# Second attention in pairs of 64-row matmuls, and a bias in the middle of a mixture's sum: one change to a two-layer gated cross-attention kernel

## The chip, the cores and the metric

One core of one Trainium2 chip runs the whole kernel. The metric is the time on the device of one execution, in microseconds (us), the median of several runs.

## The reference, cut to what matters

Two layers, each a cross-attention and a mixture of experts, on x (16 samples of 56 rows of 128) with a context of 16 samples of 1500 rows of 128, all float32. The second layer's attention and the first layer's mixture are touched:

```python
# second attention: 16 heads of 8, scale 8**-0.5
q = query @ Wq + bq;  k, v = split(context @ Wkv + bkv)
scores = where(mask, -inf, einsum('bhid,bhjd->bhij', q, k) * scale)
out = einsum('bhij,bhjd->bhid', softmax(scores), v) @ Wout + bout
x = x + tanh(g) * out
# first mixture: gate logits = x @ gate_w.T + gate_b, best 2 of 8 experts, each
# relu(relu(x@w1+b1)@w2+b2)@w3+b3, weighted by the gate and summed
```

## The kernel before, in words

All 896 token rows stay on chip. Stages in order: layernorm and first attention (to about 185 us), gate and first mixture (to about 261), queries and second attention (to about 690), second mixture. Each engine has its own program (`block.sync`, `gpsimd`, `tensor`, `scalar`, `vector`), and semaphores (`wait_ge`, `then_inc`) order them; within an engine everything runs in the written order, so the order of the work around the change is written out by hand. DMAs are issued by SP's queue, but the keys' store `k12_rows` (L490) by POOL's.

**Keys and queries of the second attention.** To keep float32 accuracy with the faster fp32r operands, each key is split into a rounded part and a rest (`k12[:, 0]`, `k12[:, 1]`), each query too (`q96`). `kstack[s]` holds, for each of 4 head groups of 4 heads (32 features), three terms of 32 rows (rounded, rounded, rest), then a mask row (L96) and ones for the row of maxima (L97). `qm[s]` and `qs[s]` hold the matching queries, spread by POOL (`expand`, L521) so that each head has its own columns with zeros in the other heads' rows: `[P, HG, GH, SQ]`, 4 x 56 = 224 columns a group.

**Maxima.** `maximum` (L780): one matmul takes two heads' 112 query columns as weights and streams 512 keys over 97 rows; VectorE's `keep_max` (L1360) reduces the 512 to one value per row. 24 per sample (8 pairs of heads, 3 blocks of keys), over three banks `MB`. `turn_max` (L1365) takes the maximum of the three blocks and turns it, and `load_max` (L394) of SP writes it by four DMAs into row 97 of `qs[s]`.

**Scores.** `scores1` (L803): for a tile of 128 keys, four matmuls, one per head group, keys as weights over 128 rows, 224 query columns streamed, into one of two double banks `wide`. ScalarE's `exp1` (L1075) takes 896 columns at once. `values1` (L810) multiplies by the values, 6 small matmuls a tile in 32-column tiles, each two instructions.

**The loop.** `body1` of each engine (L828 for TensorE) goes over two samples; a sample has 6 steps of 2 tiles. A step of TensorE: two maxima of a later sample, wait for the exponential, scores of one tile, a maximum, wait until ScalarE has copied the keys or values left in the bank at the end of the last step (`k1_kept`, `v_kept`, L856 to L863), scores of the next tile, a maximum, values of two tiles, and last the keys (`keys`, L727, even steps) or values (`values`, L730, odd steps) of a later sample into `wide[slot]`. ScalarE copies them with `keep_keys` (L1079) or `keep_v` (L444) behind its two exponentials. POOL splits keys and stores them (`split_keys`, L510); SP loads them back in stacked form (`stack_keys`, L384: one DMA for the mask row, three for the terms, per block of 512 keys) and issues `load_max` ahead of the last block's.

**First mixture.** After the gate's matmuls (L681 to L684, the bias added by a matmul with a row of ones, `add_row`) VectorE works out the weights `cw`. TensorE runs the first layers of step 0, then waits for `cw`, turns it (L744), waits for the copy `cwT`, multiplies it by b3 (L749) and starts the loop over 16 half steps; VectorE copies that product as the start of the sum `acc0` (L1316) and adds the experts (L1330). In steps 1 to 14 a piece of the keys or values of samples 0 to 2 is computed early (L761). POOL fills rows 96 to 127 of both `kstack` with ones (L497) and the ones in `V` as soon as x is updated (`x_new`, L495), and then stores each early key block when `k2_kept` says so. ScalarE's early copy of sample 1's keys (L1053) waits for the store of sample 0's.

## Time and profile before

| | us |
|---|---|
| median of 3 runs | 764.71 (759.21, 764.71, 766.63) |
| the profiled execution | 760.77 |
| its span, first to last instruction | 759.1 |
| TensorE busy, of the span | 697.5 (92%) |
| TensorE weight loads | 515.1 (68%) |
| VectorE busy | 441.5 (58%) |
| ScalarE busy | 343.1 (45%) |
| POOL (GpSimd) busy | 240.7 (32%) |

Busy time says how long an engine had something running; it doesn't say what ended the waits. PE is TensorE's matmuls, PEld its weight loads, which overlap matmuls; DVE is VectorE, ACT ScalarE, SPq the DMA issues of SyncE. A float32 matmul of the program is two instructions in the profile, an fp32r one is one. L12 is line 12 of the kernel. "64*128" behind a PE row is the rows and columns of the array that it uses.

### The profile page before, as it was taken

The page shows a single profiled execution, that of the slowest core. Times are in us where ns is not written, and L with a number is a line of the kernel's source. Part 1 is how long each engine was busy: PE and PEld are TensorE (multiplying, and loading weights), DVE is VectorE, ACT ScalarE, POOL GpSimd, SP SyncE. Part 2 cuts the span into 40 slices and gives each one's busy share as a digit, 9 for nine tenths or more (in the row PEclk, how much of TensorE's full clock was granted, in tenths as well). Part 3 has the DMA queues.
Part 4 walks back from the last instruction along what each step waited for, and adds up shares of the span by engine and source line. Part 5 has one row for each costly group of instructions (what it writes and reads, how often), then busy time and mean ns, then how long its engine had stood idle before and what let it go on. Part 6 is the DMA issues. An engine that isn't in the chain of part 4 may idle for free.

```text
span 759.1 us, 16694 instructions
## 1 busy us (share of the span) xinstructions
PE 697.5 (92%) x6193; PEld 515.1 (68%) x6193; DVE 441.5 (58%) x948; ACT 343.1 (45%) x515; POOL 240.7 (32%) x209
## 2 busy tenths in 40 slices
PE   4979999898799779999999999999999999998695
PEld 3559898887566534777777777777777778554242
DVE  3465655203445669566666666666676677224877
ACT  2325554311145330555565555655566555341252
POOL 3123221001411020445465455554555550000222
PEclk9989999679599975999999999999999999996898
DMA  8627877300029601577677776777767762200000
GB/s 239 212 88 248 283 259 237 122 1 1 0 72 254 190 0 43 137 206 202 178 212 201 211 196 180 210 200 214 194 172 219 208 164 70 87 1 0 1 0 24
DMA packets 40154, 108.86 MB, mean 143 GB/s; under 512 B 6525, under 2 KB 8106, under 8 KB 40122
## 3 DMA queue, kind: packets, MB, share of 16 engines
q1 hardware_dynamic: 33210, 83.25, 41.2%
q0 software_dynamic: 6912, 25.17, 8.6%
q8 instruction: 21, 0.34, 0.2%
q14 instruction: 11, 0.09, 0.0%
HBM read 82.62 MB, written 25.72 MB: 143 GB/s over the span
## 4 chain that ended last, share of the span: by engine, by line
PE 85%; DVE 8%; DMA 2%; ACT 2%; issue 1%; SPq 1%; ACTq 0%
PE bank L813 13%; PE bank L793 12%; PE wide L806 11%; PE wide L631 7%; PE wide L732 7%; PE wide L728 7%; PE bank L673 4%; PE bank L604 3%; PE bank L617 3%; PE wide L934 3%; PE bank L800 2%; DVE mx L1363 2%; PE wide L708 2%; PE bank L700 2%; PE bank L693 2%; ACT p L1077 1%
## 5 line engine op out<-in xcount | busy, mean ns | idle before, releaser
L1363 DVE TENSOR_REDUCE mx<-bank 112x1 f32<-112x512 f32 x384 | 237.9, 683 | 109.9 <-PE bank L793 109.8
L1077 ACT ACTIVATE p<-wide 128x896 f32<-128x896 f32 x192 | 165.8, 915 | 64.6 <-PE wide L806 62.2
L793 PE MATMUL bank<-kstack,qm 97*112 97x512 f32 x384 | 164.5, 477 | 2.7 <-DVE q L1357 1.4
L806 PEld LDWEIGHTS wide<-qs,kstack 128*128 128x128 f32 x768 | 114.4, 194 | 17.4 <-ACT p L1077 3.7
L806 PE MATMUL wide<-qs,kstack 128*128 128x224 f32 x768 | 117.1, 277 | 1.6 <-ACT p L1077 1.6
L813 PE MATMUL bank<-p,V 128*32 128x168 f32 (+1 forms) x2304 | 110.6, 297 | 0.5 <-ACT p L1077 0.3
L813 PEld LDWEIGHTS bank<-p,V 128*32 128x32 f32 x2304 | 78.6, 109 | 32.1 <-issue 21.6
L793 PEld LDWEIGHTS bank<-kstack,qm 97*112 97x112 f32 x384 | 67.8, 185 | 35.0 <-issue 21.5
L515 POOL TENSOR_TENSOR k<-kf,zero 128x512 fp32r<-128x512 f32 x40 | 41.4, 1036 | 148.7 <-ACT kf L1083 148.7
L631 PE MATMUL wide<-p0T,ctxn 108*128 108x64 f32 x448 | 59.7, 296 | 4.3 <-DMA ctxn<-in_ctxn 1.9
L631 PEld LDWEIGHTS wide<-p0T,ctxn 108*128 108x128 f32 x448 | 57.4, 211 | 7.5 <-issue 7.5
L490 POOL DMA_DIRECT2D k_rows<-k x48 | 32.9, 686 | 81.6 <-DVE k L1321 56.8
L732 PE MATMUL wide<-wv,ctxT 128*128 128x128 f32 x384 | 55.0, 286 | 0.0
L474 POOL COPY qslot<-qk 128x896 f32 (+1 forms) x16 | 27.9, 1744 | 85.2 <-PE bank L617 63.1
L728 PE MATMUL wide<-ctxT,wk 128*128 128x512 f32 x96 | 53.3, 637 | 0.0
L1083 ACT ACTIVATE kf<-wide,bcol 128x512 f32<-128x512 f32 x40 | 27.5, 688 | 54.9 <-PE wide L728 54.9
L517 POOL TENSOR_TENSOR k<-kf,k 128x512 fp32r<-128x512 f32 x40 | 51.0, 1275 | 3.1
L732 PEld LDWEIGHTS wide<-wv,ctxT 128*128 128x128 f32 x384 | 46.5, 191 | 7.2 <-ACT p L1077 7.2
L448 ACT COPY V<-wide 128x512 f32<-128x512 f32 x42 | 24.8, 591 | 56.7 <-PE wide L732 56.7
L561 POOL TENSOR_TENSOR rest<-rest 128x512 f32<-128x512 f32 (+1 forms) x6 | 8.7, 1447 | 104.8 <-ACT rest L1128 104.8
L1021 ACT COPY qk<-wide 128x448 f32 (+1 forms) x32 | 30.1, 940 | 22.3 <-PE wide L631 22.3
L524 POOL TENSOR_TENSOR qm<-q,own_head 96x896 fp32r<-96x896 f32 x16 | 28.2, 1765 | 14.3 <-ACT q L1073 14.3
(173 smaller groups left out, 799.7 us busy)
## 6 DMA issues: line engine op xcount, KB each, us to landing
kstack<-k_rows SPq DMA_DIRECT2D x144, 256.0 KB
ctxT<-in_ctxT SPq DMA_DIRECT2D x32, 768.0 KB, 5.7
k_rows<-k POOLq DMA_DIRECT2D x48, 512.0 KB, 3.3
ctxn<-in_ctxn SPq DMA_DIRECT2D x16, 756.0 KB
w<-in_w SPq DMA_DIRECT2D x3, 512.0 KB
f<-in_f SPq DMA_DIRECT2D x2, 768.0 KB
kstack<-mask_rows SPq DMA_DIRECT2D x48, 8.0 KB
qs<-negmT SPq DMA_DIRECT2D x48, 1.0 KB
```

The costliest lines, as they stand in the source:

```text
L490: pool.dma_start(k12_rows[bass.ds(b, 1), :, :, cols].rearrange("o p k n -> (o p) k n"), raw(k12[:, :, cols])).then_inc(k12_stored[c], 16)
L515: nc.gpsimd.tensor_tensor(k12[:, 0, cols], kf[c][:, :], zero[:, :].to_broadcast([P, 512]), ALU.add).then_inc(kr1_done, 1)
L517: nc.gpsimd.tensor_tensor(k12[:, 1, cols], kf[c][:, :], k12[:, 0, cols].bitcast(F32), ALU.subtract).then_inc(kr2_done, 1)
L631: mm = pe.matmul(wide[s][:, half, col:col + 4 * H], ctxn[s][:, n, :], p0T[s][:, n, :, :].rearrange("p a q -> p (a q)"), start=True, stop=True)
L673: pe.matmul(dst, qk_v[:, h, (t0 + t) * P:(t0 + t + 1) * P], M[:, h, :], start=(h == 0), stop=False)
L728: pe.matmul(psum, wk1[:, :], ctxT[s][:, c * 512:(c + 1) * 512], start=True, stop=True).then_inc(k_done, 1)
L732: mm = pe.matmul(psum[:, t * P:(t + 1) * P], ctxT[s][:, (4 * c + t) * P:(4 * c + t + 1) * P], wv1[:, :], start=True, stop=True)
L793: pe.matmul(psum[0:PQ, :], q, kstack[s][0:MAX_ROW, pair // 2, c * 512:(c + 1) * 512], start=True, stop=True).then_inc(m1_done, 1)
L806: mm = pe.matmul(wide[slot][:, g // 2, (g % 2) * QCOLS:(g % 2 + 1) * QCOLS], kstack[s][:, g, t * P:(t + 1) * P], qs[s][:, g, :, :], start= ...
L813: mm = pe.matmul(PVB[row:row + 32, col:col + cnt * SQ], V[s][:, t, VH * head:VH * head + 32], p[:, head * SQ:(head + cnt) * SQ], start=(t ...
L1077: nc.scalar.activation(p1[t % 4][:, :, :], wide[slot][:, :, 0:2 * QCOLS], ACT.Exp, scale=SCALE1).then_inc(exp1_done, 1)
L1363: nc.vector.tensor_reduce(mx3[:, pair, c:c + 1], MB[m % 3][0:PQ, :], AX, ALU.max).then_inc(m1_kept, 1)
```

## The change

- **Layout.** A head group of 32 rows a term is cut in two of 16 rows (two heads each). Rows 0 to 63 of `kstack`, `qm`, `qs` hold the first two heads of each group: three terms of 16, the mask row 32, the maxima's row 33; rows 64 to 113 the other two: three terms, mask row 112, maxima 113. Queries have 2 x 56 columns a group.
- **Maxima and scores** are pairs of matmuls, one per half of the array's rows, each into its own bank: `maxima` takes two heads per matmul as before (two matmuls of 64 and 49 rows, 512 columns), `scores1` has eight matmuls of 112 columns a tile in place of four of 224. In a step a pair stands at the start and a pair behind the second scores; the single maximum between the two score groups and one of the first two go.
- **Order at the start:** the first two score tiles of sample 0 stand behind 6 of the 12 first maxima of sample 1 instead of behind all 12; the first maxima use four banks.
- **SP:** five DMAs for the terms of a key block in place of three, one for both mask rows; eight for the maxima in place of four, which wait for `qs_done` (TensorE did before). The stacked copies of biases, `own_pair`, `wo1` and `bval` are loaded in pieces: 30 small DMAs behind the first mixture's weights.
- **POOL:** clears and four weight copies (`wq1p`, `wv1p`) at the start; `expand` of half the columns; in the loop the `qs` expansion ahead of two key splits; the rests of the later queries (`late_rests`); the fills of `kstack` and `V` (now four fills of 32 rows) behind `cwT_kept` instead of `x_new`.
- **Queries:** eight banks, no waits between the matmuls; ScalarE writes the unrounded half of samples 8 to 15 too (`qf`).
- **Gate:** the bias is added by VectorE from a broadcast row instead of seven matmuls.
- **First mixture:** the sum starts with expert 0 (`tensor_scalar`), `cw` is turned behind step 0, b3's product computed behind step 1 and added there; early pieces in steps 2 to 15.

The diff, cut to its core:

```diff
+HALF = P // 2
+PART = GROWS // 2
+ONES = 2 * PART
+OTHER = HALF + 3 * PART
+MAX_ROWS = (ONES + 1, OTHER + 1)
+FIRST_EARLY = 2
+BIAS_STEP = 1
...
-    sp.dma_start(raw(kstack[s][MASK_ROW:MASK_ROW + 1, :, cols]),
+    sp.dma_start(raw(kstack[s][ONES:OTHER + 1:OTHER - ONES, :, cols]),
...
     sp.wait_ge(k12_stored[c], (b + 1) * 16)
-    for part, src in enumerate((0, 0, 1)):
+    for row, src, first, n in ((48, 0, 0, 2 * PART), (0, 0, 0, PART), (16, 1, 0, PART), (80, 0, PART, PART), (96, 1, PART, PART)):
...
 def load_max(b, s):
     sp.wait_ge(negmT_done, b + 1)
+    sp.wait_ge(qs_done, b + 1)
     for r in range(4):
         n = min(32, PQ - 32 * r)
-        sp.dma_start(raw(dst[:, :, 32 * r:32 * r + n]), negmT[32 * r:32 * r + PAIRS, 0:n]).then_inc(c_loaded[s], 16)
+        for p, row in enumerate(MAX_ROWS):
+            dst = qs[s][row:row + 1, :, :, :].rearrange("o g h q -> o g (h q)")
+            sp.dma_start(raw(dst[:, :, 32 * r:32 * r + n]), negmT[32 * r + HG * p:32 * r + HG * p + HG, 0:n]).then_inc(c_loaded[s], 16)
...
-            pool.wait_ge(x_new, 2)
+            pool.wait_ge(cwT_kept, 2)
             for s in range(SLOTS):
-                nc.gpsimd.memset(kstack[s][MASK_ROW:P, :, :].bitcast(F32), 1.0).then_inc(kones_done, 1)
+                nc.gpsimd.memset(kstack[s][ONES:HALF, :, :].bitcast(F32), 1.0).then_inc(kones_done, 1)
+                pool.wait_ge(kones_done, 2 * s + 1)
+                nc.gpsimd.memset(kstack[s][96:P, :, :].bitcast(F32), 1.0).then_inc(kones_done, 1)
...
             for t in range(NT):
-                pe.matmul(PS[6][:, t * E0:(t + 1) * E0], xT[:, t * P:(t + 1) * P], gwT[:, :], start=True, stop=False)
-                mm = add_row(PS[6][:, t * E0:(t + 1) * E0], rows[:, 2 * D:2 * D + E0], E0)
+                mm = pe.matmul(PS[6][:, t * E0:(t + 1) * E0], xT[:, t * P:(t + 1) * P], gwT[:, :], start=True, stop=True)
...
             for s in range(NS):
...
                 layer3(s)
-                if s == 0:
+                if s == BIAS_STEP - 1:
+                    turn_weights()
+                if s == BIAS_STEP:
+                    weigh_biases()
+                if s == FIRST_EARLY:
                     pe.wait_ge(b3_kept, 2)
...
-                q = qm[s][0:MAX_ROW, pair // 2, 2 * (pair % 2):2 * (pair % 2) + 2, :]
-                pe.matmul(psum[0:PQ, :], q, kstack[s][0:MAX_ROW, pair // 2, c * 512:(c + 1) * 512],
-                          start=True, stop=True).then_inc(m1_done, 1)
+                for p, part in enumerate((slice(0, HALF), slice(HALF, OTHER + 1))):
+                    psum = MB[(m + p) % 3] if first is None else PS[(first + p) % 4]
+                    pe.matmul(psum[0:PQ, :], qm[s][part, g, :, :], kstack[s][part, g, c * 512:(c + 1) * 512],
+                              start=True, stop=True).then_inc(m1_done, 1)
...
             def scores1(s, t, slot):
                 for g in range(HG):
-                    mm = pe.matmul(wide[slot][:, g // 2, (g % 2) * QCOLS:(g % 2 + 1) * QCOLS],
-                                   kstack[s][:, g, t * P:(t + 1) * P], qs[s][:, g, :, :], start=True, stop=True)
+                    for p, part in enumerate((slice(0, HALF), slice(HALF, OTHER + 2))):
+                        mm = pe.matmul(wide[slot][:, p, g * PQ:(g + 1) * PQ], kstack[s][part, g, t * P:(t + 1) * P], qs[s][part, g, :, :],
+                                       start=True, stop=True)
...
-            for m in range(FIRST_MAX):
-                maximum(1, 1, 0, m, first=NM + m)
-            pe.wait_ge(v_kept, SLOTS * KC)
-            pe.wait_ge(c_loaded[0], 64)
-            scores1(0, 0, 1)
-            scores1(0, 1, 0)
+            for m in range(0, FIRST_MAX, 2):
+                if m == FIRST_MAX // 2:
+                    pe.wait_ge(v_kept, SLOTS * KC)
+                    pe.wait_ge(qf_kept, HG)
+                    pe.wait_ge(c_loaded[0], 128)
+                    scores1(0, 0, 1)
+                    scores1(0, 1, 0)
+                maxima(1, 1, 0, m, first=NM + m)
...
                 for u in range(STEPS):
-                    next_maxima(u, (0, 1))
+                    next_maxima(u, (0,))
                     pe.wait_ge(exp1_done, b * KT + t0 + 2)
                     next_scores(t0 + 2, slot)
-                    next_maxima(u, (2,))
...
                     next_scores(t0 + 3, 1 - slot)
-                    next_maxima(u, (3,))
+                    next_maxima(u, (2,))
...
+                if s > BIAS_STEP:
+                    dve.wait_ge(b3_kept, min(s - BIAS_STEP, 2))
+                    if s < 2:
+                        ins = nc.vector.tensor_scalar(acc0[:, t0 + t, :], src, coef, None, ALU.mult)
+                if s == BIAS_STEP - 1:
+                    keep_weights()
+                if s == BIAS_STEP:
+                    add_biases()
```

## Rows read from the trace of the kernel before

**Rows 1.** Windows: busy time of each engine in three stretches, clock, DMA

```profile
core 0: us, PE busy (x) PEld busy (x) DVE busy (x) ACT busy (x) POOL busy (x), PEclk, DMA share, GB/s
190.50:207.60 17.10, 14.12 (x42) 9.78 (x43) 6.79 (x24) 2.20 (x4) 7.99 (x6) 0.50 0.00 0
...
282.70:306.60 23.90, 23.29 (x66) 12.56 (x68) 21.02 (x37) 3.60 (x4) 0.00 (x0) 0.50 0.11 34
306.60:640.00 333.40, 333.40 (x3466) 259.10 (x3458) 222.34 (x394) 197.78 (x251) 169.37 (x149) 1.00 0.71 192
```

**Rows 2.** Timeline, PE's matmuls in a loop step: start us, us, engine line op

```profile
502.81 0.60 PE L806 MATMUL wide<-qs,kstack 128*128 128x224 f32 x4
503.26 0.40 PE L793 MATMUL bank<-kstack,qm 97*112 97x512 f32 x1
503.49 0.61 PE L806 MATMUL wide<-qs,kstack 128*128 128x224 f32 x4
503.93 0.39 PE L793 MATMUL bank<-kstack,qm 97*112 97x512 f32 x1
504.26 1.15 PE L813 MATMUL bank<-p,V 128*32 128x168 f32 x24
...
507.44 0.60 PE L806 MATMUL wide<-qs,kstack 128*128 128x224 f32 x4
...
508.21 1.15 PE L813 MATMUL bank<-p,V 128*32 128x168 f32 x24
```

**Rows 3.** The same stretch: weight loads of second scores, ScalarE's copies (V, keys)

```profile
503.26 0.65 PEld L806 LDWEIGHTS wide<-qs,kstack 128*128 128x128 f32 x4
...
507.32 0.54 PEld L806 LDWEIGHTS wide<-qs,kstack 128*128 128x128 f32 x4
...
502.55 0.59 ACT L448 COPY V<-wide 128x512 f32<-128x512 f32 x1 [1.35 <-PE wide L732]
...
506.58 0.69 ACT L1083 ACTIVATE kf<-wide,bcol 128x512 f32<-128x512 f32 x1 [1.40 <-PE wide L728]
```

**Rows 4.** Timeline, PE: the head products on 64-row halves

```profile
41.71 2.06 PE L587 MATMUL wide<-wo,wv 64*128 64x128 f32 x32
```

**Rows 5.** Timeline, SP's queue: loads of key terms and of the maxima

```profile
505.09 1.30 SPq L391 DMA_DIRECT2D kstack<-k_rows  x3
506.44 2.73 SPq L400 DMA_DIRECT2D qs<-negmT  x4
```

**Rows 6.** Timeline, PE: two value groups with no keys or values between

```profile
640.30 1.15 PE L813 MATMUL bank<-p,V 128*32 128x168 f32 x24
...
643.38 1.15 PE L813 MATMUL bank<-p,V 128*32 128x168 f32 x24
```

**Rows 7.** Timeline: from the first maxima to the loop's first scores

```profile
293.89 7.22 DVE L1363 TENSOR_REDUCE mx<-bank 112x1 f32<-112x512 f32 x12
294.00 2.70 SPq L400 DMA_DIRECT2D qs<-negmT  x4
...
299.94 1.88 PE L806 MATMUL wide<-qs,kstack 128*128 128x224 f32 x8
...
302.83 1.19 PE L806 MATMUL wide<-qs,kstack 128*128 128x224 f32 x4 [0.15 <-ACT p L1077]
```

**Rows 8.** Timeline: layernorm ahead of the gate, gate, first mixture

```profile
186.64 5.21 POOL L497 MEMSET kstack<- 32x6144 f32 x1 [65.16 <-DVE x L1199]
...
188.22 4.24 DVE L1188 TENSOR_SCALAR xn<-x,mv,rstd 128x128 f32<-128x128 f32 x3
...
194.07 0.60 PE L682 MATMUL wide<-gwT,xT 128*128 128x8 f32 x2 [0.65 <-DVE xT L1193]
...
201.40 3.35 PE L693 MATMUL bank<-xT,w 128*128 128x512 f32 x4
...
217.10 1.02 PE L728 MATMUL wide<-ctxT,wk 128*128 128x512 f32 x2
...
255.03 1.02 PE L728 MATMUL wide<-ctxT,wk 128*128 128x512 f32 x2
```

**Rows 9.** The page's DMA issues: KB each, us from issue to landing

```profile
k_rows<-k POOLq DMA_DIRECT2D x48, 512.0 KB, 3.3
```

More of the change, by code:

```diff
@@ L164, in build @@
         gwT = sb("gwT", [P, E0], scope=one)
+        gate_bias = sb("gate_bias", [P, E0], scope=one)
         b12 = sb("b12", [P, 2, E0], scope=one)
@@ L361, in _ @@
                 sp.dma_start(t, a[name]).then_inc(ffn0_loaded, 16)
+            sp.wait_ge(stack_cleared, 3)
+            for row, feature in ONE_TERM:
+                sp.dma_start(bq1[row:row + PART, :, :], a["bq1"][feature:feature + PART, :].unsqueeze(1).to_broadcast([PART, 2, HG])).then_inc(stack_loaded, 16)
+                sp.dma_start(own_pair[row:row + PART, :], a["own_head"][0:PART, 0:2]).then_inc(stack_loaded, 16)
+            sp.dma_start(own_pair[ONES:ONES + 1, :], a["pick"][0:1, 0:2]).then_inc(stack_loaded, 16)
+            for n in range(2 * HG):
+                p, g = divmod(n, HG)
+                row, feature = n * PART, g * GROWS + p * PART
+                sp.dma_start(wo1[row:row + PART, :], a["wo1"][feature:feature + PART, :]).then_inc(stack_loaded, 16)
+                sp.dma_start(bval[row:row + PART, :], a["bcol"][feature:feature + PART, :]).then_inc(stack_loaded, 16)
+            sp.dma_start(gate_bias[:, :], a["rows"][:, 2 * D:2 * D + E0].to_broadcast([P, E0])).then_inc(ffn0_loaded, 16)
             def next_keys(s, b):
@@ L533, in _ @@
             expand(qm[1], 1, qm_done)
+            pool.wait_ge(qf_kept, HG)
             pool.wait_ge(q1_kept, 2 * HG)
-            pool.wait_ge(q2_kept, 2 * HG)
+            pool.wait_ge(qm_done, 2)
+            for n, rows_ in enumerate((slice(ONES, HALF), slice(HALF, HALF + PART))):
+                part = q112[rows_, :, 448:TOK]
+                nc.gpsimd.tensor_tensor(part, qf[rows_, :, :], part.bitcast(F32), ALU.subtract).then_inc(late_rests, 1)
+                pool.wait_ge(late_rests, n + 1)
             def body1(i, s, more):
@@ L731, in values @@
                 for t in range(4):
[L732 removed]
+                    mm = pe.matmul(psum[:, t * P:(t + 1) * P], ctxT[s][:, (4 * c + t) * P:(4 * c + t + 1) * P], wv1p[:, :], start=True, stop=True)
                 mm.then_inc(v_done, 1)
             NS = 2 * E0
+            pe.wait_ge(turned_weights, 4)
             pe.wait_ge(x_new, 2)
@@ L816, in values1 @@
                 mm.then_inc(pv_done, 1)
-            for m in range(NM):
-                maximum(0, 0, 0, m, first=m)
-            for m in range(FIRST_MAX):
-                maximum(1, 1, 0, m, first=NM + m)
-            pe.wait_ge(v_kept, SLOTS * KC)
-            pe.wait_ge(c_loaded[0], 64)
-            pe.wait_ge(qs_done, 1)
-            scores1(0, 0, 1)
-            scores1(0, 1, 0)
+            for m in range(0, NM, 2):
+                maxima(0, 0, 0, m, first=m)
+            for m in range(0, FIRST_MAX, 2):
[6 more added lines that the diff above has]
+                maxima(1, 1, 0, m, first=NM + m)
             def body1(i, s, more, last):
@@ L835, in next_maxima @@
                         if u < 3 and not final:
-                            maximum(b + 1, 1 - s, i + s, FIRST_MAX + 4 * u + k)
+                            maxima(b + 1, 1 - s, i + s, FIRST_MAX + 4 * u + k)
                         if u >= 3 and not last:
-                            maximum(b + SLOTS, s, i + 1, 4 * (u - 3) + k)
+                            maxima(b + SLOTS, s, i + 1, 4 * (u - 3) + k)
                 def next_scores(t, slot):
```

197 lines of the change are left out of this document (115 added, 82 removed).

## The prediction

> **What bounds the kernel now.** I read the stages by windows first. From 306.6 to 640 us, the two-sample loop of the second attention, TensorE has no idle time and its clock is granted in full; in two earlier stretches it runs at the half level, 1.2 GHz: 190.5 to 207.6 (gate and start of the first mixture) and 282.7 to 306.6 (first maxima) [rows 1]. Then the timeline of one loop step (6 per sample). A step has 2 maxima, 4 scores, 1 maximum, 4 scores, 1 maximum, 24 value instructions, then either keys of a later sample (call it a K step) or values of one (a V step). The pieces, by the distance from start to start: a maximum 0.23 us (503.26 to 503.49), four scores 0.45 (502.81 to 503.26), the last maximum with the change to 32-column tiles 0.32, so about 0.09 for the change [rows 2]. From one value group to the next it is 3.95 us for K (504.26 to 508.21) and 3.98 for V.
>
> The waits decide more than the busy share. The second score group of a step writes the bank from which ScalarE still copies the keys or values that TensorE left at the end of the previous step. After V, that copy runs from 502.55 to 503.14 and the weights of the second group are loaded at 503.26, 0.12 later: nearly at once. After K, the copy ends at 507.27 and the weights load at 507.32: here TensorE already waits for it [rows 3]. So a loop that looks bound by TensorE alone is, at this point, tied to TensorE, then ScalarE, then TensorE.
>
> **Change, part 1: maxima and scores on halves.** A pair of 64-row matmuls is new for these operands. The trace has the form once, in the head products: 32 instructions of 64x128 (16 pairs, weights of 128 columns) at full clock. The group lasts 2.06; less its last instruction 1.78 lie between 16 pair starts, 0.12 each, with the change into this mode in the first of them, so 0.11 without it [rows 4]. The full-array scores now take 0.45/4 = 0.11. Both loads of a pair lie beside each other, but a load of 128 columns sets the pace, not the 224 streamed columns; halving them to 112 saves nothing. So scores: 0 (bounds: -0.05 per pair if the load were no limit; +0.11 if loads of two halves came one after the other). I take 0, the row nearest in form. Maxima stream 512 columns, so a pair takes 0.23 to 0.24 in place of 0.46: a step loses 0.46 of TensorE work, and all of it ahead of the copy's wait: before the wait stood three maxima (0.69), now one pair (0.23); behind it one maximum, now one pair.
>
> That is the point: nothing after the wait gets shorter, and the wait comes no sooner, since the copy starts when TensorE has left the keys or values. K: the second group starts where it starts today, gain 0. V: the weights can load at 503.14 + 0.05 = 503.19; with no matmul in front the first matmul follows 0.12 behind (as after K, 507.32 to 507.44), at 503.31 in place of 503.49: gain 0.17 to 0.18 [rows 2, 3]. There are 3 V steps in each of 14 samples: 42 x 0.175 = 7.3 us. Four steps have neither K nor V (distance 3.08 us [rows 6]); there 0.46 goes, less a little for ScalarE's two exponentials, 0.4 each: 1.7. Loop: -9.0 us. Bounds: 0 (pairs slower) and -0.46 in all of 88 steps, -40.
>
> The Trainium skill, "TensorEngine Tiling (Array Packing)", Key Properties, says that changing the tiling mode drains the engine, and speaks against this change: full array, halves and 32 columns are three modes where there were two. By it there is one more change per step, from keys or values to a pair. At 0.09 each by the row above that would be 88 x 0.09 = 8 us, all the loop's gain, if it were exposed; it stands ahead of the copy's wait, where by my sum 0.2 (V) to 0.3 (K) is idle, so I take 0.
>
> SP issues 27 DMAs per sample in place of 17. Behind tile 7's scores come five key DMAs (0.435 each by 1.30/3) for three, then eight for the maxima (0.68 by 2.73/4) for four [rows 5]. Today the fourth is issued at 508.5; then the eighth at 506.44 + 0.87 + 7 x 0.68 = 512.1. The sample's last step wants it at about 514.2 (its first scores: three steps behind 502.81, less the V gain and the maxima ahead). Data follow some 1.3 behind issue when the queue is empty, so 513.4: hidden, with 0.8 to spare. If the smaller DMAs cost as much as L387's, it is late by up to 1 us a sample. POOL's two expansions halve (hidden); queue order on POOL is looser.
>
> **Part 2: start of the second attention.** The first 24 reductions are paced by VectorE at 0.60 each (7.22/12) and stay. The first maximum row goes out in eight DMAs: the last is issued at 294.0 + 7 x 0.675 = 298.7, landed about 300.1; the scores started at 299.94 [rows 7], so they start 0.2 later. But six maxima of sample 1 now stand behind them. VectorE idles from 297.5 (six reductions behind 293.89). The scores take 8 x 0.21 at half clock, a pair 0.43 and its way out 0.2, so its next reduction starts at 302.6. The pair that opens the loop waits for five of these reductions (3.1 us), so it goes at 305.8, and the next scores start at 306.4, not 302.83: 3.6 late. Their exponentials are done by then, which gives 0.6 back: +3.0 us at half clock. Bounds +1 and +6. The queries: ScalarE's and VectorE's extra pieces against four waits less, -0.2.
>
> **Part 3: first mixture.** (a) POOL's 5.21 us memset starts with the second half of the layernorm, and VectorE's three xn instructions take 4.24 us where 0.86 is usual: it is held until the memset ends. The memsets now come later: -3.4. (b) The gate loses 14 of 28 small instructions of 0.262 each (194.07 to 201.40 over 28): -3.7; VectorE adds one 0.25 step. (c) TensorE no longer stands still for the gate weights: today come the first layers (201.4), the gate weights turned, the biases (14 small matmuls), then the loop with its first early piece at 217.10; twelve pieces on it is 255.03, 3.16 a step, 2.3 of it layers and 0.85 the piece [rows 8]. After: first layers from 194.4 at half clock; the clock rises about as long after dense work begins as today (201.4 to 207.6), near 200.8; then layer3(0) ends 202.3, weights turned 203.1, layers of s=1 205.3, biases 206.8, layers of s=2 209.2, the first piece. Against 217.10 that is 7.9, and one more step of layers (2.3) is behind it: -10.2 with (a) and (b) in it. (d) Given back: four memsets (20.8 + 2.2) now start at 204.8 and hold POOL to 227.8. Its first store of keys is issued only then and lands 3.3 later [rows 9], 231.1; the keys of sample 1 are computed from 209.2 + 6 x 3.16 = 228.2 and may be kept from 229.2 but for this: 1.9 late, of which 0.7 is slack: +1.3. (e) The last piece now stands behind the last layer: +0.15. Together -8.7. Bounds: -3 (clock stays at half longer; reductions held by memsets) and -12.
>
> The 30 small DMAs on SP at the start (0.43 each, 13 us behind 26.9 us) end before SP's next step at 47.9: 0. POOL's four copies of weights, some 2 us, lie ahead of work wanted at 46 us: 0. Reordered heads, other banks: 0.
>
> **Sum.** -9.0 + 3.0 - 0.2 - 8.7 = -14.9 against the profiled execution, 760.8 us (span 759.1): 745.9. The median of the three runs was 764.7 (759.2 to 766.6), 4 above it; I put the new median 2 above my sum: 748.
>
> **Rivals.** One: TensorE alone sets the loop, the copy's wait is met in time. For it: 100% busy. Against it: 0.05 us from copy's end to load after K. Loop -40: 760.8 - 40 + 3 - 8.9 = 715. Chance 0.04. Two, slower than before: loads of two halves take turns for these operands. Place: the four pairs behind the copy's wait, +0.11 each, and what the first four overrun, 0.05: 92 x 0.49 = +45; 760.8 + 45 + 3 - 8.9 = 800. It turns the sign from 0.15 per pair on. Against it: 0.11 to 0.12 a pair in the head products. Chance 0.05. Three: the maxima's DMAs are late at the last step, 0.3 to 1 us in 14 samples, +4 to +14: 750 to 760, centre 755. Chance 0.13. Four: the mixture gives its gain back by POOL's long memsets (held VectorE, stores late) and half clock, -3 in place of -8.7: 752 to 754. Chance 0.15. Forecast: 0.63.
>
> So faster by over 1% (under 757.1; 1% is about what a measurement of this kernel tells): 0.63 + 0.04 + 0.09 + 0.13, less for what I have not seen, 0.80; within 1% 0.13; slower 0.07. Range 738 to 761: term bounds -40 and +45 are left out as unlikely, rivals three and four are in.
>
> **What would show it.** Right: value group to value group 3.95 after K and 3.81 after V; weights of the second score group loading 0.05 behind the copy's end in both; TensorE idle 0.2 to 0.4 us ahead of it; pairs of scores every 0.11; no xn of 4 us; first early piece near 209 us; first scores near 291 (300.1 less 9) and the loop's first keys 3 us later relative to them. Wrong: K steps shorter than 3.9; score pairs at 0.15 or more; a wait for the maxima's load in the sample's last step; a longer stall than 1.3 at the second sample's first keys.

## The result, and the profile of the changed kernel

The changed kernel takes 758.4 us (median of 20 runs) against 764.4 us for the kernel before on the same chip; ratio 0.9933, 95% interval 0.9905 to 0.9961. It is faster, by 6 us instead of the 17 that the forecast of 748 meant. All ratios here are to the kernel before, and they leave out executions in a slower state of the chip (over 1.5% above the fastest of the same kernel), so they differ a little from the quotient of two medians.

| | before | after |
|---|---|---|
| profiled execution, us | 760.8 | 762.1 |
| its span, us | 759.1 | 760.4 |
| TensorE busy | 697.5 (92%) | 675.6 (89%) |
| hardware DMA queue (q1), share of 16 engines | 41.2% | 48.4% |
| its bytes, MB | 83.25 | 83.66 |

The two spans say the opposite of the medians. So I cut each trace at five events: the first update of x behind the first attention (x1), the last update of x behind the first mixture, the first reduction of maxima, the first and the last value group. The table gives x1 and the distances between the events in us; queries are the stage up to the first reduction, rest is what follows the last value group:

```
kernel                      x1     mixture  queries  start   loop    rest
before                      173.5  91.1     14.5     26.6    368.8   84.7
after                       178.3  89.5     14.8     29.5    365.0   83.4
16-row loads (e1)           172.3  90.7     16.0     26.6    377.3   84.7
two-group loads (e12)       173.3  92.3     14.8     26.6    368.8   87.1
four maxima DMAs (e2)       175.0  88.3     14.8     27.1    361.1   83.7
context first (e3)          177.5  81.9     14.8     29.5    363.8   87.1
two banks (e4)              177.2  87.2     14.7     29.5    362.3   84.6
early fills (e5)            176.9  91.8     14.8     29.5    367.1   87.1
old start (e6)              178.1  89.6     14.8     26.4    366.9   83.5
wider loads (e7)            169.8  93.9     14.8     29.5    368.7   84.7
combined (e8)               171.0  86.2     14.8     27.1    361.8   84.6
mixture mended (e9)         174.6  79.7     14.8     29.5    364.0   86.9
best, two engines (e10)     174.0  79.4     14.7     25.5    362.8   87.1
best, one engine (e11)      184.7  79.3     14.8     25.5    362.1   85.4
```

From "after" down, but for e1 and e12, all kernels have the same code up to x1, and x1 still lies between 169.8 and 184.7. Up to 185 us TensorE waits 6.6 us for contexts from DRAM (`ctxn`) in the profile after and 1.9 in the one before. So the 4.8 us by which the profiled after is behind at x1 lie within the spread of one and the same code, and can't be put down to the change. The stages behind it differ by -1.6 +0.3 +2.9 -3.8 -1.3 = -3.5; the medians of the whole differ by -6. I compare stages from here on.

The table also says how much one profile of a stage is worth. Kernels with the same code in a stage differ: the loop of after, e3, e5 and e9 took 363.8 to 367.1, the mixture of after, e2, e4 and e6 87.2 to 89.6 and that of before, e1 and e12 90.7 to 92.3, and the rest 84.7 to 87.1 in before, e1 and e12. So the -1.3 in the rest is not shown to come from the change, and a difference of 3 us in the loop between two single profiles isn't shown either, unless waits or steps explain it. The start is steadier (26.6 three times, 29.5 six times).

**The loop** went as forecast in the step. The timeline of two steps of the changed kernel, the first behind values, the second behind keys (start us, us, engine line operation; the pieces of rows 2 and 3):

```profile
515.29 0.48 PE L853 MATMUL bank<-kstack,qm 64*112 64x512 f32 x2
515.39 1.18 PEld L867 LDWEIGHTS wide<-qs,kstack 64*128 64x128 f32 x16
515.40 0.59 ACT L477 COPY V<-wide 128x512 f32<-128x512 f32 x1 [1.42 <-PE wide L782]
515.61 1.08 PE L867 MATMUL wide<-qs,kstack 64*128 64x112 f32 x16
...
515.81 2.55 DVE L1450 TENSOR_REDUCE mx<-bank 112x1 f32<-112x512 f32 x4 [1.30 <-PE bank L853]
...
516.55 0.48 PE L853 MATMUL bank<-kstack,qm 64*112 64x512 f32 x2
...
516.97 1.15 PE L874 MATMUL bank<-p,V 128*32 128x168 f32 x24
...
518.05 1.13 PE L778 MATMUL wide<-ctxT,wk 128*128 128x512 f32 x2
...
519.21 0.69 ACT L1147 ACTIVATE kf<-wide,bcol 128x512 f32<-128x512 f32 x1 [1.28 <-PE wide L778]
...
519.42 1.18 PE L867 MATMUL wide<-qs,kstack 64*128 64x112 f32 x16
```

From value group to value group it is 3.84 us behind V and 3.92 or 3.84 behind K, before 3.98 and 3.95. The weights of the second score group load 0.05 us behind the end of ScalarE's copy in both (515.99 and 516.04 behind V), as forecast. An undisturbed sample takes 23.13 in place of 23.79: 14 times 0.66 is 9.2; the forecast had 7.3 in these steps and 9.0 with the four bare ones. The pairs of scores start 0.11 apart. But most samples are not undisturbed. The view of waits between 330 and 600 us names DMAs, which in the kernel before it doesn't:

```profile
PE bank L853 <- DMA kstack<-k_rows: 2.7, 6, 1.1
...
PEld wide L867 <- DMA qs<-negmT: 1.6, 2, 1.1
...
PE wide L867 <- DMA qs<-negmT: 0.9, 2, 0.8
```

(us in total, times, longest. PE and PEld wait for the same load, so the last two rows are not to be added: both show the wait that ends at 332.04, 1.06 by the weight load and 0.75 by the matmul.) And windows of the loop, before and after, show the DMA engines busier for the same traffic; the last two columns are their share and GB/s:

```profile
330.00:600.00 270.00, 270.00 (x2806) 209.32 (x2804) 179.24 (x318) 161.32 (x205) 141.22 (x125) 1.00 0.74 203
```

```profile
335.00:600.00 265.00, 261.64 (x3331) 190.33 (x3330) 183.09 (x318) 160.87 (x204) 121.55 (x124) 1.00 0.90 206
```

**The start** costs what was forecast: +2.9. TensorE waits 4.2 us for the last of the maxima's eight DMAs, VectorE 5.1 behind it, at a granted clock of 0.52 from 282.6 to 314.4:

```profile
297.49 4.98 SPq L429 DMA_DIRECT2D qs<-negmT  x8
...
303.61 1.96 PE L867 MATMUL wide<-qs,kstack 64*128 64x112 f32 x16 [4.16 <-DMA qs<-negmT]
...
306.09 3.68 DVE L1450 TENSOR_REDUCE mx<-bank 112x1 f32<-112x512 f32 x6 [5.07 <-PE bank L853]
```

**The first mixture** begins as forecast and better. xn takes 0.86, the gate 14 instructions, and the first early piece starts 21.3 us behind the second update of x (212.06 less 190.77) in place of 31.1, with one more step of layers (2.3) behind it: -12.1, forecast -10.2. The rest of the stage has one step of layers less and yet takes 8.3 us more, so 10.5 are lost again. The gate's rows, then POOL's stores, SP's queue and TensorE's early pieces of keys:

```profile
193.03 0.86 DVE L1252 TENSOR_SCALAR xn<-x,mv,rstd 128x128 f32<-128x128 f32 x3
...
195.14 3.15 PE L733 MATMUL wide<-gwT,xT 128*128 128x8 f32 x14 [0.65 <-DVE xT L1257]
```

```profile
230.33 2.24 POOL L535 DMA_DIRECT2D k_rows<-k  x3 [0.35 <-POOL V L548]
```

```profile
233.72 3.31 SPq L418 DMA_DIRECT2D kstack<-k_rows  x5
...
237.78 3.72 SPq L418 DMA_DIRECT2D kstack<-k_rows  x5
...
242.22 2.43 SPq L418 DMA_DIRECT2D kstack<-k_rows  x5
244.69 0.42 SPq L439 DMA_DIRECT2D ctxT<-in_ctxT  x1
```

```profile
235.31 1.12 PE L778 MATMUL wide<-ctxT,wk 128*128 128x512 f32 x2 [1.09 <-DVE k L1396]
257.01 2.07 PE L778 MATMUL wide<-ctxT,wk 128*128 128x512 f32 x2 [6.36 <-DMA ctxT<-in_ctxT]
260.65 2.08 PE L778 MATMUL wide<-ctxT,wk 128*128 128x512 f32 x2 [0.28 <-DVE k L1396]
```

Read it as a chain, from the bottom: TensorE stands 6.4 us for the third sample's context and comes back at half clock (the same matmuls take 2.07 instead of 1.02). That load was issued at 244.69, because on SP's queue it stands behind 15 loads of stacked keys; these wait for POOL's stores, and POOL issued the first three at 230.33, behind its four fills. The small wait of 1.09 at 235.31 is the one that the forecast had. In the kernel before, the load was issued at 234.08 and nobody waited for it.

### The profile page after: what moved, and what is told of

It is laid out like the page before. It is cut to its first block, busy times and chain, and to the rows that moved or that the text cites. A ratio compares the mean times of both kernels' runs of the same rounds, so it can differ in the third digit from the quotient of the medians.

```text
span 760.4 us, 18435 instructions
## 1 busy us (share of the span) xinstructions
PE 675.6 (89%) x6947; PEld 484.6 (64%) x6947; DVE 442.5 (58%) x949; ACT 345.2 (45%) x519; POOL 231.2 (30%) x217
## 3 DMA queue, kind: packets, MB, share of 16 engines
q1 hardware_dynamic: 35612, 83.66, 48.4%
q0 software_dynamic: 6912, 25.17, 9.2%
## 4 chain that ended last, share of the span: by engine, by line
PE 61%; DMA 15%; DVE 8%; SPq 7%; POOL 3%; ACT 3%; issue 3%; ACTq 0%; DVEq 0%; POOLq 0%
PE bank L874 10%; PE wide L867 10%; PE bank L853 7%; DMA ctxn<-in_ctxn 6%; PE wide L682 6%; PE wide L782 5%; PE wide L778 5%; PE bank L724 4%; DMA kstack<-k_rows 4%; SPq L418 3%; PE wide L995 3%; SPq L429 2%; DVE mx L1450 2%; PE bank L860 2%; PE bank L655 2%
## 5 line engine op out<-in xcount | busy, mean ns | idle before, releaser
L1450 DVE TENSOR_REDUCE mx<-bank 112x1 f32<-112x512 f32 x384 | 244.5, 685 | 109.8 <-PE bank L853 108.9
L867 PEld LDWEIGHTS wide<-qs,kstack 50*128 50x128 f32 (+1 forms) x1536 | 108.1, 190 | 18.7 <-issue 6.6
L867 PE MATMUL wide<-qs,kstack 64*128 64x112 f32 (+1 forms) x1536 | 110.0, 274 | 7.8 <-DMA qs<-negmT 5.8
L853 PE MATMUL bank<-kstack,qm 64*112 64x512 f32 (+1 forms) x384 | 96.0, 497 | 13.7 <-DVE mx L1450 8.6
L853 PEld LDWEIGHTS bank<-kstack,qm 64*112 64x112 f32 (+1 forms) x384 | 35.1, 179 | 59.6 <-DVE mx L1450 36.9
L778 PE MATMUL wide<-ctxT,wk 128*128 128x512 f32 x96 | 55.6, 662 | 7.7 <-DMA ctxT<-in_ctxT 6.4
L782 PE MATMUL wide<-wv1p,ctxT 128*128 128x128 f32 x384 | 55.0, 286 | 0.0
L782 PEld LDWEIGHTS wide<-wv1p,ctxT 128*128 128x128 f32 x384 | 46.5, 191 | 7.2 <-ACT p L1141 6.5
L542 POOL MEMSET kstack<- 32x6144 f32 x2 | 10.4, 5210 | 81.3 <-DVE cwT L1383 81.2
```

Source lines behind the costliest of these rows:

```text
L778: pe.matmul(psum, wk1[:, :], ctxT[s][:, c * 512:(c + 1) * 512], start=True, stop=True).then_inc(k_done, 1)
L782: mm = pe.matmul(psum[:, t * P:(t + 1) * P], ctxT[s][:, (4 * c + t) * P:(4 * c + t + 1) * P], wv1p[:, :], start=True, stop=True)
L853: pe.matmul(psum[0:PQ, :], qm[s][part, g, :, :], kstack[s][part, g, c * 512:(c + 1) * 512], start=True, stop=True).then_inc(m1_done, 1)
L867: mm = pe.matmul(wide[slot][:, p, g * PQ:(g + 1) * PQ], kstack[s][part, g, t * P:(t + 1) * P], qs[s][part, g, :, :], start=True, stop=True)
L1450: nc.vector.tensor_reduce(mx3[:, HG * p + g, c:c + 1], psum[0:PQ, :], AX, ALU.max).then_inc(m1_kept, 1)
```

## The experiments

**e1 and e12: is it the 16-row loads?** The changed kernel's key blocks come by one DMA of 32 rows and four of 16, before by three of 32. Both runs take the kernel before, and cut each of its three DMAs in two: by rows (e1) or by head groups (e12). Both have six DMAs of 128 KB in pieces of 2 KB.

```diff
 # e1
-    sp.dma_start(raw(kstack[s][part * GROWS:(part + 1) * GROWS, :, cols]), ...)
+    for first in (0, GROWS // 2):
+        sp.dma_start(raw(kstack[s][part * GROWS + first:part * GROWS + first + GROWS // 2, :, cols]), ...)
 # e12
+    for g in (0, HG // 2):
+        sp.dma_start(raw(kstack[s][part * GROWS:(part + 1) * GROWS, g:g + HG // 2, cols]), ...)
```

> The kernel before, whose three DMAs of 32 rows per key block are cut into six of 16 rows; nothing else. Theory A (small row counts keep the DMA engines longer, and that is where the loop's late key loads of the changed kernel come from): the DMA share in the loop rises from 0.74 to 0.85 or more at the same GB/s, some samples wait 1 to 3 us for kstack, and the time rises by 1 to 6 us. Theory B (the eight DMAs of the maxima do it): the share stays within 0.02 of 0.74 and the time within 1 us.

> The control for the first run: the kernel before with six key DMAs per block again (same number, same 128 KB, same 2 KB pieces), but each of 32 rows and two head groups instead of 16 rows and four. Theory (the number of rows a DMA writes sets how long it keeps the DMA engines): DMA share in the loop 0.74 to 0.78, first to last value group within 2 us of 368.8, ratio to before 0.998 to 1.003. Rival (the number of DMAs, or their issue on SP's queue, does it): share 0.9 or more and the loop near 377 as with 16 rows, ratio 1.005 to 1.01. The Trainium skill, page SBUF, State Buffer, section on the DMA port swizzle, states 104 GB/s for 16 partitions and 189 for 32; by it the theory would hold.

e1: ratio 1.0072 (1.0035 to 1.0109), the loop 377.3 in place of 368.8. e12: ratio 0.9994 (0.9951 to 1.0037), the loop 368.8. The same window of both:

```profile
330.00:600.00 270.00, 265.52 (x2735) 203.19 (x2734) 175.26 (x311) 157.33 (x200) 136.59 (x121) 1.00 0.93 195
```

```profile
330.00:600.00 270.00, 270.00 (x2795) 209.33 (x2794) 179.31 (x318) 161.06 (x206) 140.50 (x126) 1.00 0.71 201
```

The share is 0.93 with 16 rows and 0.71 with 32, at the same number and size of DMAs, and the hardware queue's share of the whole is 50.8% against 39.7% at 83.26 MB both. So theory A holds, with a larger effect than the 1 to 6 us expected, and the pair is what shows it: not SP's issues, not the packets (35514 in both), but the rows that one DMA writes. The Trainium skill, "SBUF — State Buffer", section "Door 1: The DMA port swizzle", says that a DMA's speed goes by how many of the memory's 16 DMA ports its partitions reach, four for partitions 0 to 15 and eight for 0 to 31; the direction agrees with these two runs, and its figures, 104 and 189 GB/s for one transfer of 1 MiB alone, no run here shows.

**e2: four DMAs for the maxima.**

```diff
-    for p, row in enumerate(MAX_ROWS):
-        dst = qs[s][row:row + 1, :, :, :]...
-        sp.dma_start(..., negmT[32 * r + HG * p:32 * r + HG * p + HG, 0:n])
+    dst = qs[s][MAX_ROWS[0]:MAX_ROWS[1] + 1:MAX_ROWS[1] - MAX_ROWS[0], :, :, :]...
+    sp.dma_start(..., negmT[32 * r:32 * r + PAIRS, 0:n])
```

> The changed kernel with the row of maxima written by four DMAs (two destination rows each) in place of eight. Theory: SP's queue is free 2.4 us earlier in each sample and at the start; the 4.2 us wait for qs at the start shrinks to 1.5 or less, the waits for qs in the loop (3.3 us in two samples) go, those for kstack stay: 3 to 5 us less than the changed kernel, ratio to before 0.987 to 0.990. Rival: the small DMAs are cheap and the wait is set by VectorE's transposition: ratio stays 0.993.

Ratio 0.9857 (0.9803 to 0.9911). Near what was expected: the wait at the start is 1.8 (1.5 or less was expected), the start 27.1 (-2.4), the loop 361.1 (-3.9; e11, with the same four DMAs, has 362.1). Between 330 and 600 us no wait for qs is left, and of those for kstack 1.6 of 2.7 us stay:

```profile
292.96 2.62 SPq L428 DMA_DIRECT2D qs<-negmT  x4
...
296.69 1.96 PE L866 MATMUL wide<-qs,kstack 64*128 64x112 f32 x16 [1.77 <-DMA qs<-negmT]
```

```profile
PE bank L852 <- DMA kstack<-k_rows: 1.6, 5, 0.5
```

**e3: the context load ahead on SP's queue.**

```diff
 sp.wait_ge(mask_stored, 16)
+sp.wait_ge(v_done, KC)
+sp.dma_start(ctxT[0][:, :], a["ctxT"][SLOTS]).then_inc(ctxT_loaded[0], 16)
 for s in range(SLOTS):
     ...
-    if s == 0:
-        sp.wait_ge(v_done, KC)
-        sp.dma_start(ctxT[0][:, :], a["ctxT"][SLOTS]).then_inc(ctxT_loaded[0], 16)
```

> The changed kernel with the load of the third sample's context issued ahead of the first two samples' stacked key loads in SP's queue, in place of behind the first sample's. Theory (the mixture's gain was eaten by this load, which stands on SP behind loads that wait for POOL's late stores): TensorE's 6.4 us wait at the third sample's first keys goes and the half clock behind it, the mixture takes 66 us from the update of x to the next in place of 73.4: ratio to before 0.983 to 0.985. Rival (the stall only moves to the first maxima, whose stacked keys come later): mixture shorter, the queries to the first reduction longer by as much, ratio 0.990 or more.

Ratio 0.9795 (0.9703 to 0.9887, four runs). The 6.4 us wait and the half clock behind it are gone; what is left is 2.0 and 0.9 for the keys' copies. The mixture takes 81.9, 7.6 less, and the queries' stage is no longer for it (14.8): the stall was not moved. From the second update of x to the first behind the mixture, as the expectation counts it, it is 65.8 us.

**e5: POOL's fills early again.**

```diff
-            pool.wait_ge(cwT_kept, 2)
+            pool.wait_ge(x_new, 2)
```

> The changed kernel with POOL's fills of kstack and V started again as soon as x is updated. Theory (late stores, then a queue behind them, took the mixture's gain): VectorE's xn is held again by the memset (about 4.2 us in place of 0.86, +3.4), but the stores leave on time, so the 1.1 us wait for them and the 6.4 us wait for the third sample's context go: from the first update of x to the end of the mixture about 84.5 us, against 89.5 in the changed kernel and 81.9 with the context load moved. Rival (the order of SP's queue alone makes the stall, whatever POOL does): 91 us or more, the stall still there.

The stall goes, as the theory says: the stores leave one by one (225.98, 228.66, 231.90) and the context's load at 241.1 is in time. But the stage takes 91.8 (one run), neither the 84.5 of the theory nor with the stall of the rival, because the fills now hold VectorE for longer than I put in:

```profile
190.01 5.21 POOL L542 MEMSET kstack<- 32x6144 f32 x1 [66.73 <-DVE x L1263]
...
191.59 9.02 DVE L1252 TENSOR_SCALAR xn<-x,mv,rstd 128x128 f32<-128x128 f32 x3
...
207.18 4.77 DVE L1359 COPY left<-probs 128x56 f32<-128x56 f32 x1
```

Four fills, not two: xn is held over two of them (9.02) and a copy of 56 elements of the gate over another (4.77 where such steps take 0.2). The two rows hold 8.2 and 4.6 us over their usual time, and the stage is 12.1 longer than in e9 below (79.7), where the fills are late and nothing waits long behind them. So with four fills, starting them early costs some 12 us; the forecast's 3.4 was for the two fills of the kernel before. The Trainium skill, "SBUF — State Buffer", section "Who interferes with whom", has copies and tensor_scalar among the VectorE operations that can want the port pair shared with GpSimd, of which one blocks the other for a whole instruction; both held rows are of these kinds, while the subtractions and reductions beside them took 0.21 to 0.22.

**e9: the fills cut in two,** with e3's edit: the first sample's fills, its three stores, then the second's.

```diff
-            for n in range(SLOTS * KC + 2):
-                pool.wait_ge(k2_kept, n + 1)
-                store_keys(n // KC, n % KC)
+                for n in range(s * KC, (s + 1) * KC + 2 * s):
+                    pool.wait_ge(k2_kept, n + 1)
+                    store_keys(n // KC, n % KC)
```

> The changed kernel with the third sample's context load ahead of the stacked loads, and POOL's fills cut in two: the first sample's buffers, then the stores of its keys, then the second sample's buffers. Theory (what is left of the mixture's loss, 2 to 3 us, is the wait of the second sample's keys for the first sample's stores): that wait goes and the stage takes 79 to 80 us, against 81.9 with the context load alone; ratio to before 0.979 to 0.983. Rival (the fills now held back make the second sample's stacked loads and so the first maxima late, or hold VectorE at a worse place): 82 or more, or the queries' stage over 15.

Ratio 0.9812 (0.9779 to 0.9846). The mixture takes 79.7, and one wait of 0.9 is left. Against before's 91.1 the stage gives 11.4: this is what the change's own edits bring when nothing but that wait is late behind them.

**e6: all 12 first maxima ahead of the scores.**

```diff
-                if m == FIRST_MAX // 2:
-                    ...
-                    scores1(0, 0, 1)
-                    scores1(0, 1, 0)
                 maxima(1, 1, 0, m, first=NM + m)
+            scores1(0, 0, 1)
+            scores1(0, 1, 0)
```

> The changed kernel with the first two score tiles behind all 12 first maxima of the second sample, as before, in place of behind 6 of them. Theory (six maxima behind the scores delay the pair that opens the loop by their reductions at half clock): from the first reduction to the first value group 26.6 to 27.2 us in place of 29.46. Rival (the eight DMAs of the maxima set the start, whatever the order): 29 or more.

The start takes 26.4, 3.1 less, and the scores start at the same distance from the first reduction as in the changed kernel (21.0 us; 303.48), so what follows them is shorter. The order and the DMAs don't simply add: with eight DMAs the new order costs 3.1 (29.5 against 26.4), with four 1.6 (e2's 27.1 against e11's 25.5); and the eight cost 2.4 with the new order and 0.9 with the old. The loop behind it was 1.9 longer in this one profile, and 1.0 longer in e11 than in e2; both lie within the spread of equal code, so whether some of it is paid back stays open.

**e4: does the copy bind the steps?** Keys and values of the loop go half into each bank of a pair, ScalarE copies one half, VectorE the other.

```diff
-    nc.scalar.activation(kf[c][:, :], psum, ACT.Identity, bias=...)
+    nc.scalar.activation(kf[c][:, 0:256], psum[:, 0, 0:256], ACT.Identity, bias=...)
 # VectorE
+    nc.vector.tensor_scalar(kf[c][:, 256:512], psum[:, 1, 0:256], bcol[:, 0:1], None, ALU.add)
```

> The changed kernel with keys and values of the loop written half to each bank of a pair and copied by two engines at once, ScalarE one bank, VectorE the other. Theory (every K and V step is bound by the copy's end, with idle TensorE time of 0.1 to 0.25 us ahead of it): steps go from 3.92 to about 3.70 after K and 3.84 to about 3.70 after V, loop 10 to 17 us shorter, ratio 0.972 to 0.982, if the DMAs keep up. Rival 1 (the steps are bound by TensorE): steps as before, ratio 0.993. Rival 2 (the loop's DMAs are the next limit): steps shorten, but waits for kstack and qs grow from 5.8 us to 10 or more, ratio 0.985 to 0.99.

Ratio 0.9959 (0.9909 to 1.001). The gain of the theory doesn't come: the last copy ends 1.62 behind the start of the values in place of 1.78 and the step still takes 3.84 or 3.85. K comes down to 3.82, in other steps 3.89. A V step of this kernel:

```profile
531.63 1.15 PE L894 MATMUL bank<-p,V 128*32 128x168 f32 x24
...
532.70 1.16 PE L803 MATMUL wide<-wv1p,ctxT 128*128 128x128 f32 x8
533.79 0.48 PE L873 MATMUL bank<-kstack,qm 64*112 64x512 f32 x2
...
533.90 0.37 ACT L486 COPY V<-wide 128x256 f32<-128x256 f32 x1 [1.37 <-PE wide L803]
533.90 0.42 DVE L486 COPY V<-wide 128x256 f32<-128x256 f32 x1 [0.88 <-PE wide L803]
534.11 1.00 PE L887 MATMUL wide<-qs,kstack 64*128 64x112 f32 x16
534.31 1.95 DVE L1475 TENSOR_REDUCE mx<-bank 112x1 f32<-112x512 f32 x3
...
535.05 0.49 PE L873 MATMUL bank<-kstack,qm 64*112 64x512 f32 x2
...
535.47 0.81 PE L894 MATMUL bank<-p,V 128*32 128x168 f32 x18
```

From start to start: value group 1.07, the values V 1.09, the first pair of maxima 0.32, scores 0.94, the last pair 0.42: 3.84. I had put 0.23 and 0.32 for the two pairs. The view of waits shows none in this step, yet there is one, between the scores and the last pair. The last of the 16 score matmuls starts at 534.83 and the pair at 535.05, 0.21 behind; where nothing holds the pair (most K steps of the changed kernel) it is 0.11. What ends it is VectorE: the first of its three reductions runs from 534.31 to 535.00, and the pair starts 0.05 behind its end. The maxima have three banks, and the kernel lets a pair start only when the first maximum of the pair before is reduced:

```python
pe.wait_ge(m1_kept, b * NM + (m - 1))
```

It is so in all 40 V steps between 325 and 640 us, and in 36 of 38 K steps, at 0.05 to 0.06 each time, whatever the copy does. A pair held in this way also stands 0.41 ahead of the values in place of 0.37, so about 0.15 of a V step is this wait (an estimate: 0.63 less 0.48 for the last pair's two distances), and TensorE's own work would be near 3.69, the 3.70 of the theory. So the edit did free the time of the copy, and a limit that neither the theory nor a rival named took it. In the changed kernel both limits lie together in a V step: the second score weights load 0.05 behind the copy, and the last pair starts 0.05 behind the reduction (516.55 behind 516.50) in 40 of 40, only 0.02 later than the scores would have allowed. Its K steps are bound by the copy alone. No run gives the maxima a fourth bank, so what the loop takes without this wait is not measured.

**e7: wider loads, by another layout in DRAM.** Two DMAs of 32 rows and two of 16; the store takes two DMAs.

```diff
-    "k12_rows", (B, P, 2, SKP)
+    "k12_rows", (B, 2 * HG, 2, PART, SKP)
-    for row, src, first, n in ((48, 0, 0, 2 * PART), (0, 0, 0, PART), (16, 1, 0, PART), (80, ...), (96, ...)):
+    for row, half, n in ((0, 0, 2), (80, 1, 2), (48, 0, 1), (64, 1, 1)):
```

> The changed kernel with the keys' rows in DRAM laid out by half and term, so that a block comes back by two DMAs of 32 rows and two of 16, in place of one of 32 and four of 16; the store takes two DMAs. Theory (each 16-row DMA keeps the DMA engines longer for its bytes): DMA share in the loop falls from 0.90 to 0.80 to 0.84, the waits for kstack shrink to less than 1 us in all, first to last value group 362 to 363 us in place of 365. Rival (what costs is the number of DMAs or of packets, and the store's second DMA adds one back): share 0.88 or more, loop as it was.

Ratio 1.0036 (0.9968 to 1.0105), a miss. The loads did what the theory said, the hardware queue's share of the whole fell from 48.4% to 41.1%. But the store is now 13824 packets in place of 6912, and the software queue that writes it rose from 9.2% to 14.3%; so the share in the loop fell to 0.85 only. The waits for kstack fell to 1.7, but the loop takes 368.7: now the maxima's row is late, the weight loads wait for it 7.4 us in place of 1.6, the matmuls 3.7 in place of 0.9.

```profile
PEld wide L868 <- DMA qs<-negmT: 7.4, 11, 1.1
PE wide L868 <- DMA qs<-negmT: 3.7, 8, 0.7
PE bank L854 <- DMA kstack<-k_rows: 1.7, 4, 0.7
```

A store now holds POOL for 1.21 us instead of 0.68, and the expansion of qs, for which SP waits before it sends the maxima (`qs_done`), stands behind it. But that is not what makes them late: in each sample of the loop the expansion ended before VectorE had turned the maxima (532.20 and 532.63 in one), and SP sent them at 533.64, right behind its loads of keys. They are late on their way: by the landings in the traces the last of the eight arrives 3.2 to 3.8 us behind its issue in 12 of 13 samples of the loop, in the changed kernel 1.6 to 2.7 in 12 of 13. What slows them there, the store's packets or the wider loads ahead of them, no run separates. In the mixture the backlog of stores is six DMAs in place of three, and TensorE waits 4.2 us for it instead of 1.1.

**e8: four edits together** (e2, e3, e4, e7), with the expectation written without e7's result.

> All four edits that promise something on the changed kernel: context load ahead, four DMAs for the maxima, wider key DMAs, keys and values over two banks with copies by two engines. By the stages measured one by one: mixture -7.6, start -2.4, loop -3.9 (maxima), -2.7 (banks) and -1 to -2 (wider DMAs): 17 to 19 us less than the changed kernel, ratio to before 0.968 to 0.973. If the edits of the loop overlap (all act on the same waits): ratio 0.973 to 0.978.

Ratio 0.9854 (0.9801 to 0.9906): less than expected. The mixture takes 86.2 instead of 81.9, with a wait of 5.1 for the stores, which is e7's edit. A sum over stages holds only for edits whose own effect has been measured.

**e10 and e11: the version that beats both.** e2, e6 and e9 together, in e10 with e4's two engines, in e11 without.

> The mended mixture, four DMAs for the maxima, all 12 first maxima ahead of the scores, and the copies of keys and values over two banks by two engines. By stages: mixture 79 to 80 (changed kernel 89.5), start 26.4 (29.5), loop 359 to 361 (365): 17 us less than the changed kernel, ratio to before 0.968 to 0.973. Rival (the two engines' copies take VectorE's time from the reductions and the gain of the loop is the four DMAs' alone): the same time as the run without them, within 1 us.

> As the run before, with ScalarE alone copying keys and values. If the copy binds only some K steps (0.03 to 0.1 us in 40 of them), the loop is 1.5 to 2.5 us longer than in the run before; if it binds none, the same; if it bound every K and V step, 10 or more.

e10: 744.4 us (median of 6), ratio to before 0.9709 (0.9669 to 0.9749). e11: 745.7 us, 0.9771 (0.9741 to 0.9801). Both beat both kernels. The loops, 362.8 and 362.1, differ by less than loops of equal code do, and the totals' intervals touch: the two engines' copies are not shown to be worth anything, which fits the wait for VectorE in e4. The rest is in the mixture (79.4) and the start (25.5).

## Why the prediction was wrong in size, by its own steps

**The loop, -9.0: step right, sum wrong.** "42 x 0.175 = 7.3 us" was 42 x 0.14 = 5.9; K, put at 0, gave 0.03 to 0.11; together 0.66 a sample in place of 0.53. The bare steps went from 3.08 to 2.90 and 2.76 where no DMA was late, less than the 0.43 forecast for each. The reading that nothing behind the copy's wait gets shorter was right for the kernel before. That V would stay bound there alone (3.81) was not: the path of a step also goes from the first pair of maxima to VectorE's reduction and back to the last pair, and e4 shows that this path holds 3.84 by itself. The forecast has no term for it. The other failed term of the sum is "a pair takes 0.23 to 0.24": it is 0.32 ahead of scores, and ahead of the values, where 0.32 was put, 0.37, or 0.41 when VectorE has held it.

The failed sentence is "hidden, with 0.8 to spare", on SP's queue. I counted issues and lateness behind them, and put the arrival 1.3 behind the last issue. No row shows 1.3: by the landings in the trace of the kernel before it was 1.6 with an empty queue and 1.9 to 3.1 in the loop. In the changed kernel, where a sample did wait, the last of the eight was issued at 563.23 and the scores started at 566.63, 3.4 behind. Rival three had the maxima's DMAs late and was right in part (two samples between 330 and 600 us, 1.6 us of the loads' waits; e2 wins 3.9). The other part was no rival at all: that a DMA of 16 rows keeps the engines longer than one of 32 (e1 against e12: 0.93 and 0.71 of their time). First to last value group gave 3.8 instead of 9.0.

**Mode changes, put at 0.** In e4's V step the last of 8 value matmuls (0.112 apart) starts at 533.587 and the pair of maxima at 533.792, so 0.09 is there for the change of the array's division, the price that I took from rows 2. It is not hidden as I had it: it delays the first pair, and so the reduction for which the last pair waits. In e4 that path alone sets the V step and the 0.09 counts in full. In the changed kernel the copy's path ends only 0.02 earlier, so at most 0.07 of it counts (an estimate: 0.02, and 0.04 to 0.05 for the held pair), some 3 us in 42 V steps. The Trainium skill's rule cited in the forecast ("TensorEngine Tiling (Array Packing)", Key Properties), that a change of tiling mode drains the engine, bore on this kernel after all. The steps still came out near the forecast, since the copy's end and VectorE's reduction lie within 0.03 of each other there.

**The start, +3.0:** measured +2.9. The scores start 0.2 later relative to the first reduction, as forecast (21.0 for 20.8), and the order behind them makes the rest: e6 took it away. But e2, which sends the maxima sooner, took 2.4 of it as well; it takes both, the order and the eight DMAs, to cost 2.9, and the forecast put nearly all of it on the order.

**The first mixture, -8.7: measured -1.6.** Between the means of the four and the three profiles with the same code in this stage it is -2.7. (a) to (c) gave -12.1 for the -10.2 forecast. (d) "Given back" named one wait, the keys' (1.3; measured 1.1). The step that failed is that it followed POOL's late stores to TensorE, and not to SP's queue, where the stacked loads wait for each of them and a load for TensorE stands behind. I had the queue's rows for the loop and not for this stretch. e3 moves this one load and the stage is 7.6 shorter. Rival four was nearest in size (-3) and had the stores' lateness, but not this way. (a) was right against the kernel before (xn 4.24 to 0.86); what it left out is that four fills in the old place would have cost 12 (e5).

**The queries, -0.2:** +0.3.

## What to carry to other kernels

When one engine's work is moved later, follow it through every queue that waits for it, and ask what stands behind the waiting entry: here a load that had nothing to do with the late stores. Cutting a DMA in two by partitions is not the same as cutting it in two by columns: compare the DMA share at equal GB/s before and after. When a wait is taken away and the time stays, look for the instruction that now ends just ahead of the held one, also where the view of waits shows nothing: here a bank that VectorE had not read. And compare profiles stage by stage from common events, since a single span hid a gain of 3.5 us behind 4.8 us that arose in an earlier stage.

## What the runs showed that I had not expected

- Six DMAs of 128 KB keep the DMA engines 0.93 of the time with 16 rows each and 0.71 with 32 rows each, at 195 and 201 GB/s (e1, e12).
- In V steps the last pair of maxima starts 0.05 us behind the end of VectorE's reduction of the pair before, in 40 of 40 steps of the changed kernel and of e4. With three banks for the maxima VectorE is on the path of a loop that shows TensorE busy all the time.
- A fill by GpSimd held a VectorE copy of 128 x 56 for 4.77 us and three xn for 9.02 (e5), while reductions and two-operand steps beside it ran at 0.2.
- With the same code ahead of it, the end of the first attention lay between 169.8 and 184.7 us in eleven profiles. Whether the changed kernel's start is slower than that of the kernel before (three profiles of its code, 172.3 to 173.5) can't be told from these, and stays open.
